# Four GpSimd subtractions move from the last chunk of a scan to behind it

### Which function is being tuned?

```python
x = x + scan(layernorm(x), W_xproj, W_dt, b_dt, A_log, D)      # d = 128, 16 states
#   h = h * exp(dt*A) + x_t * dt * B_t ;  y_t = sum_n h * C_t ;  y = y + x * D
x = x + ffn(layernorm(x), router_weight, ff_pre_act_weight, gate_weight, ff_post_act_weight)
#   probs = softmax(h @ router.T); top 2; sort by weight; keep the first 640 of each expert
#   out = sum over the kept experts of weight * ((pre * silu(gate)) @ post.T)
```

### What does the change do?

The four subtractions leave the loop over the last chunk's steps. They now stand behind the last product and behind `rstd2(NC - 1)`, the four small operations that make the second layer norm's factors for the last chunk, and ahead of the gathers of rows. Their operands, their order and the semaphores that they wait for and raise stay the same.

```diff
                     product(c, vv)
-                    if c == NC - 1 and vv in (1, 2, 4, 5):
-                        e, k = ((0, 0), (0, 1), None, (1, 0), (1, 1))[vv - 1]
-                        pool.wait_ge(s_in_high, 2 * e + k + 1)
-                        g.tensor_tensor(win_p[:, e, 1, k], win_s[:, e, k], win_p[:, e, 0, k].bitcast(F32),
-                                        ALU.subtract).then_inc(s_in_low, 1)
...
             rstd2(NC - 1)
+            for e in range(2):
+                for k in range(2):
+                    pool.wait_ge(s_in_high, 2 * e + k + 1)
+                    g.tensor_tensor(win_p[:, e, 1, k], win_s[:, e, k], win_p[:, e, 0, k].bitcast(F32),
+                                    ALU.subtract).then_inc(s_in_low, 1)
+
             def gathers(e):
```

### Where does the old version spend its time?

One profiled execution on the slowest core, in us unless ns is written; L12 is line 12 of the kernel. 1 busy time (PEld: TensorE's weight loads), 2 busy tenths in 40 slices (PEclk: granted clock), 3 DMA queues, 4 the chain that ended last, 5 costly groups with the idle time before them and its releaser, 6 DMA issues.

```text
span 299.6 us, 4363 instructions
## 1 busy us (share of the span) xinstructions
PE 252.8 (84%) x1443; PEld 185.4 (62%) x1443; DVE 223.1 (74%) x551; ACT 125.9 (42%) x270; POOL 217.2 (73%) x174
## 2 busy tenths in 40 slices
PE   8998999999999998989199799999999999695000
PEld 5653555445455445437068699999999989595000
DVE  3989999999999999999698777787878544331000
ACT  4665457456746544601200335373643736233000
POOL 2499998987999778982005766878777877686672
PEclk9999999999999999999779999999999999979655
DMA  8084320241035001101301224365463643332332
GB/s 213 33 224 173 85 55 2 70 105 37 0 74 123 14 2 35 35 0 37 105 1 30 53 52 144 37 149 117 82 141 44 152 73 44 34 29 27 35 26 18
DMA packets 20615, 20.29 MB, mean 68 GB/s; under 512 B 2608, under 2 KB 14704, under 8 KB 20592
## 3 DMA queue, kind: packets, MB, share of 16 engines
q1 hardware_dynamic: 13040, 14.56, 17.0%
q0 software_dynamic: 7040, 5.25, 13.8%
q10 hardware_dynamic: 512, 0.19, 0.4%
HBM read 10.75 MB, written 5.05 MB: 53 GB/s over the span
## 4 chain that ended last, share of the span: by engine, by line
PE 51%; POOL 18%; DVE 13%; issue 9%; DMA 4%; ACT 3%; POOLq 1%; ACTq 0%; DVEq 0%
PE psum L1515 11%; PE psum L1330 9%; PE psum L1494 6%; POOL out L1211 6%; POOL ring L1159 6%; PE psum L1496 5%; PE psum L1495 5%; PE psum L1294 4%; DVE ring L506 4%; PE psum L1269 3%; DVE ring L515 2%; DMA out<-ring,sid 2%; PE psum L1473 2%; POOL xn L1100 2%; DMA wdt_s<-in_wdt 2%
## 5 line engine op out<-in xcount | busy, mean ns | idle before, releaser
L1159 POOL TENSOR_TENSOR ring<-ring,cbc 128x1024 f32<-128x1024 f32 x31 | 73.4, 2372 | 9.1 <-PE psum L1330 5.0
L1211 POOL DMA_INDIRECT out<-ring,sid x40 | 63.1, 1578 | 18.6 <-issue 10.1
L515 DVE TENSOR_TENSOR_SCAN ring<-psum,ring 128x1024 f32<-128x1024 f32 x32 | 73.5, 2300 | 0.0
L1199 POOL DMA_INDIRECT ring<-rows,gid x40 | 38.7, 968 | 33.2 <-DVE gid L747 21.9
L1330 PE MATMUL psum<-ring,cst 128*128 128x512 f32 x128 | 60.4, 596 | 2.2 <-POOL ring L1159 2.2
L917 ACT ACTIVATE psum<-psum,nega 128x510 f32<-128x510 f32 x64 | 39.5, 656 | 40.7 <-PE psum L1294 39.6
L1294 PE MATMUL psum<-stack,sel_r 128*128 128x512 f32 x116 | 48.0, 500 | 2.7 <-DVE ring L515 1.9
L1034 ACT ACTIVATE ring<-psum 128x320 f32<-128x320 f32 x64 | 28.0, 438 | 47.9 <-PE psum L1496 47.9
L789 DVE TENSOR_TENSOR ring<-psum,ring 128x320 f32<-128x320 f32 x64 | 31.2, 491 | 22.3 <-ACT ring L1034 17.2
L1494 PE MATMUL psum<-parts,win_p 128*128 128x320 f32 x128 | 41.9, 328 | 6.1 <-DVE ring L789 4.0
L506 DVE TENSOR_TENSOR ring<-psum,bbc 128x512 f32<-128x512 f32 x64 | 41.1, 693 | 0.9 <-PE psum L1293 0.9
(11 more groups left out here) (169 smaller groups left out, 289.4 us busy)
## 6 DMA issues: line engine op xcount, KB each, us to landing
stack<-parts SPq DMA_DIRECT2D x16, 256.0 KB, 3.8
win_s<-in_wg SPq DMA_DIRECT2D x8, 256.0 KB, 3.8
win_s<-in_w SPq DMA_DIRECT2D x8, 256.0 KB, 3.9
w_s<-in_w SPq DMA_DIRECT2D x8, 256.0 KB, 2.9
xt<-in_x SPq DMA_DIRECT2D x4, 256.0 KB, 4.5
out<-xt SPq DMA_DIRECT2D x4, 256.0 KB, 3.5
rows<-xn SPq DMA_DIRECT2D x4, 256.0 KB, 2.4
ring<-rows,gid POOLq DMA_INDIRECT x40, 2.8
```

The costliest lines, as they stand in the source:

```text
L515: v.tensor_tensor_scan(hh[:, s].rearrange("p a b -> p (a b)"), decays(c, vv), uu[:, s].rearrange("p a b -> p (a b)"), 0.0, ALU.mult, ALU.a ...
L1159: g.tensor_tensor(hc[:, s], hh[:, s], cb, ALU.mult).then_inc(s_product, 1)
L1211: g.indirect_dma_start(out=out, out_offset=bass.IndirectOffsetOnAxis(ap=sid[:, b, q:q + 1], axis=0), in_=ye[:, b, q, :], in_offset=None, c ...
```

### What were the times without the change?

| | us |
|---|---|
| median of 3 runs | 301.54 |
| the 3 runs | 301.54, 302.57, 301.54 |
| span of the profiled execution, first to last instruction | 299.6 |
| PE busy in the span | 252.8 |
| VectorE (DVE) busy | 223.1 |
| GpSimd (POOL) busy | 217.2 |
| ScalarE (ACT) busy | 125.9 |

### What happened to the run time?

New time over old: 1.0074, so slower.

| | before | after |
|---|---|---|
| median | 301.54 us (6 runs, 301.48 to 302.57) | 304.18 us (6 runs, 303.28 to 305.18) |
| ratio, 95% interval | | 1.0074 [1.0057, 1.0092] |
| span of the profiled execution | 299.6 us | 303.4 us, of a run that took 305.18 us |
| GpSimd's first gather begins | 159.27 us | 162.91 us |

The kernel is slower by 0.74% by the ratio, which stands on record with its interval and is not the quotient of the medians; those differ by 2.64 us. By the first gather the profiled run has lost 3.64 us, and by the end of the span 3.8 us, so the loss is made ahead of the gathers.

The account below looks back on a forecast made before the run. Where the change acts, the last products on GpSimd were taken to bound the kernel. A loss of 1.2 us at VectorE less 0.8 us gained gave +0.4 us: 301.9 us, range 300.4 to 304.2 us.

Parts of the forecast that it names:

- the subtraction ahead of the next to last product holds up the end of the scan: Last products on GpSimd: the next to last waits for the subtraction ending at 127.70 us; without it, about 1.1 us sooner.
- a hindrance by GpSimd: At the last products: VectorE waiting for GpSimd's running instruction may eat 0.3 us of the gain.
- the sum over the states and the transposes hang on these products and carry the gain: After the two closing half products: sum over the states, transposes, norm and logits hang on them; about 1.1 us sooner.
- VectorE would pay for it behind the scan: Behind the scan: the moved subtractions, some 5 us, make VectorE operations wait, costing about 1.2 us in all.
- Which operations wait: VectorE operations on two SBUF operands: the one at 144.12 us and one or two behind lose 0.2 to 1 us each.
- The rival on the slow side: Three normalising operations at 140.64 us each wait a whole subtraction: 3.6 us less 0.8, 304.3 us; no separate chance given.
- no change that counts: Whole kernel: +0.4 us, forecast 301.9 us; chance 0.69 for within 0.5%.
- Slower by over 0.5%: Whole kernel: the outcome of a slowdown beyond 0.5%, chance 0.23.

### Why the prediction missed the loss

The main cause of the slower kernel is that VectorE's three operations that normalise the last rows wait for GpSimd's subtractions, one after another: 3.74 us instead of 0.85, +2.89 us on the path. With subtractions of half the length they took 2.12 us and the kernel 301.94 us; with GpSimd told to begin behind them they took 0.86 us and the kernel 302.52; the change as it stands takes 304.18 us.

- That the subtraction ahead of the next to last product holds up the end of the scan: right. The predicted gain of 1.1 us, of which 0.8 was to remain, measured 0.86 us, and 0.81 us where the subtractions were moved to the end of the third chunk, with a time of 301.12 us. That 0.8 remained was in part luck: the 0.3 us were taken off for a hindrance by GpSimd, and none shows in the last pair of scans, which took 4.51 us as against 4.50.
- That the sum over the states and the transposes hang on these products and carry the gain: the path was another. TensorE's side was done 0.56 us before VectorE took up its result. What carried the gain was VectorE's own queue, where an operation of the choice of experts on two SBUF operands ends just behind the last half product, at 133.86 us before and 133.87 after, and no wait shows behind it up to the normalising operations. The prediction had read this operation as a wait, and had not put it on the path.
- That VectorE would pay for it behind the scan: right in kind. An operation that had been seen to end together with a GpSimd instruction was rightly read as a wait for that instruction's end.
- Which operations wait: this step failed. The prediction gave the wait to "a VectorE operation on two SBUF operands" and so charged 1.2 us to the choice of experts, at 144.12 us of the kernel before and behind it. The normalising operations, which take one tensor from SBUF and per-row factors, were taken in the sum to run freely. They wait as well, and they come first and use up the time of three subtractions. The choice of experts was not hindered at all: its operation took 0.19 us, as before.
- The rival on the slow side, that each of the three normalising operations waits for a subtraction, was what happened; its 3.6 us measured 2.89, since the first began shortly after a subtraction had begun and each operation's own 0.28 us lies within the 3.74. That its 304.3 us came so near to the measured 304.18 is luck: the 0.7 us that it had too much about equal the next term, which it did not have.
- A term was missing: the wait leaves TensorE with little to do from 141.2 us on, the granted clock drops to 0.50, and the logits' eight matmuls take 1.84 instead of 1.03 us. With 16 more matmuls on zeros they took 1.03 us and the kernel 303.44 us.
- The forecast of "no change that counts", with 301.9 us and a loss of 0.4 us, was therefore wrong: 304.18 us, a loss of 2.64 us between the medians, a ratio of 1.0074 [1.0057, 1.0092]. Slower by over 0.5% had been given a chance of 0.23. The time lies within the range given, 300.4 to 304.2 us, at its very top; it got there by the rival's wait and the clock, not by the terms of the sum.

What stays open: the six runs of the changed kernel spread from 303.28 to 305.18 us. The profiled one, the slowest, holds a wait of 0.83 us early in the scan that has nothing to do with the change; whether the fastest ones kept the granted clock through the wait was not seen, as they have no trace. Their mean granted clock over the whole run was 0.945 and 0.944, that of the other four 0.934 to 0.942, which does not say where it differed. So the near agreement of the profiled run's terms (2.84 us) with the medians (2.64 us) may be partly chance.

The Trainium skill, "SBUF — State Buffer", section "Who interferes with whom", says that VectorE and GpSimd share one pair of SBUF ports as an exclusive lock for a whole instruction, that `tensor_scalar` can enter a mode that needs the pair if its operands meet certain conditions, that `tensor_tensor` with both inputs in SBUF contends with GpSimd's reads, and that `tensor_reduce` on Trainium2 does not contend. By that rule the normalising operations, which are of the `tensor_scalar` kind, could have to wait for the subtractions, and the trace agrees: 3.74 against 0.85 us for them, 1.21 and 0.97 against 0.19 us for two operations on two SBUF inputs, and 0.19 us for reductions under the same subtractions. In one place the trace differs, and the measurement decides: two `tensor_tensor` operations on two SBUF operands began and ended while a GpSimd instruction of 1.01 us, a power on 128x4 elements, ran, and took 0.26 and 0.25 us, no longer than without it. No run here shows in which mode the normalising operations ran.

### What carries over to other kernels?

Work that is taken off one engine's stretch of the path is not free where that engine is idle: look at what the neighbour does there. Here VectorE's operations waited for whole GpSimd instructions, so 5 us of GpSimd work beside three short operations cost 2.9 us, and halving the instructions' length halved that cost or better (1.27 us). Better still is a place where the neighbour runs operations that do not wait, as in the scan, where two multiplications with a PSUM operand took 1.25 us and a scan of 1024 columns 2.27 us whether a subtraction ran beside them or not: with the same four subtractions at the end of the third chunk and the start of the last, and ScalarE's rounding moved ahead with them, the kernel took 301.12 us against 301.67 us before.

### What did the runs show of the hardware?

- VectorE operations that waited for GpSimd: tensor-scalar from SBUF to SBUF in f32 (three in 3.74 us instead of 0.85) and tensor-tensor on two SBUF operands (1.21 and 0.97 us instead of 0.19). Operations that did not, under the same GpSimd instructions: copies from PSUM, reductions from SBUF, the reciprocal, tensor-tensor with one PSUM operand.
- Not every GpSimd instruction had this effect: beside a power on 128x4 elements that took 1.01 us (from 139.07 us in the changed kernel), VectorE's tensor-tensor operations on two SBUF operands took 0.26 and 0.25 us, as such operations took 0.26 us with GpSimd idle.
- When both engines had work of that kind in their queues, VectorE got one operation in at each end of a GpSimd instruction, and GpSimd was hardly held up by it: its four subtractions took 5.04 us where three VectorE operations waited for them, and 1.26 to 1.29 us each in the scan of the kernel before.
- ScalarE was not hindered: its own normalisation of 128 rows took 0.49 us beside a subtraction and 0.49 us without.
- TensorE's granted clock fell from 1.00 to 0.50 where, after unbroken work, it had only three transposes with idle time between them, and eight matmuls then took 1.84 instead of 1.03 us; with 16 more matmuls on zeros ahead of the transposes it stayed at 1.00 and they took 1.03 us.
